# Graph layer: six column tiles instead of five, two of them copied one superstep ahead, with another order in VectorE's step

## The diff under test

Six tiles of a superstep come from the column copy instead of five, so that GpSimd fetches 59 instead of 60; the two new ones belong to group 3 and are copied in the superstep before, and the last superstep has two of them too. VectorE copies ten chunks of 32 columns in a superstep instead of eight, ScalarE fourteen instead of twelve, of which one stands right behind the shift. `here` gets two buffers and is made one group earlier than M; the step of VectorE runs in another order. The sync queue fetches its tile, stores, loads and lists in another order.

```diff
     SP_TILE = (8, GT - 1)
-    COL_TILES = ((7, GT - 2), (7, GT - 1), (9, GT - 1), (10, GT - 2), (10, GT - 1))
+    COL_TILES = ((3, GT - 2), (3, GT - 1), (7, GT - 2), (7, GT - 1), (9, GT - 1), (10, GT - 1))
     OFF_POOL = (SP_TILE,) + COL_TILES
     ROW_B = 4 * D
     LOADS = 32
     CHUNKS = P // LOADS
 
 
-    DVE_TILES, ACT_TILES = (0, 3), (1, 2, 4)
-    DVE_STEPS = tuple((n,) for n in range(8))
-    DVE_CHUNKS = [(i, c) for i in DVE_TILES for c in range(CHUNKS)]
-    ACT_CHUNKS = [(i, c) for i in ACT_TILES for c in range(CHUNKS)]
-    TURNS = ((6, (0, 1)), (8, (2,)), (10, (3, 4)))
+    AHEAD_ACT, AHEAD_DVE, FULL_DVE, FULL_ACT, SHARED, LAST_ACT = range(len(COL_TILES))
+    EARLY = (AHEAD_ACT, AHEAD_DVE)
+    DVE_CHUNKS = [(FULL_DVE, c) for c in range(CHUNKS)] + [(SHARED, c) for c in range(CHUNKS // 2)]
+    ACT_CHUNKS = [(SHARED, c) for c in range(CHUNKS // 2, CHUNKS)] + [
+        (i, c) for i in (FULL_ACT, LAST_ACT) for c in range(CHUNKS)]
+    DVE_STEPS = (0, 1, 2, 3, 4, 5)
+    AHEAD_STEPS = (6, 7, 8, 10)
+    TURNS = ((2, (AHEAD_ACT, AHEAD_DVE)), (6, (FULL_DVE, FULL_ACT)), (8, (SHARED,)), (10, (LAST_ACT,)))
     NEV = len(TURNS)
     NCT = len(COL_TILES)
     FUSE = 3
     NDC, NAC = len(DVE_CHUNKS), len(ACT_CHUNKS)
+    HALF_P = P // 2
     assert sorted(i for _, tiles in TURNS for i in tiles) == list(range(NCT))
+    assert NDC == len(DVE_STEPS) and len(AHEAD_STEPS) == CHUNKS and all(COL_TILES[i][0] < LAST_G - 1 for i in EARLY)
...
-        here = sb("here", [P, GT, WIN])
+        here = sb("here", [P, 2, GT, WIN])
...
             if isinstance(s, int) and s == S_LAST:
-                return tiles_in(LAST_G, j) if j < LAST_G else 0
+                return tiles_in(LAST_G, j) - len([1 for i in EARLY if j == COL_TILES[i][0]]) if j < LAST_G else 0
...
+        def with_turn(s, n):
+
+            return with_columns(s) or (n == 0 and isinstance(s, int) and s == S_LAST)
+
+        def copies_ahead(s):
+
+            return not isinstance(s, int) or BUILD <= s < S_LAST
...
+                def superstep(s, more):
+
+                    list_rows(s)
+                    hold(sp, s_agg, s * SG - SG + (SP_TILE[0] + 1))
+                    hold(sp, s_rnow, (s - COL0) * 16 + 16)
+                    fetch_rows(s, 0, LOADS)
+                    store_and_load(1, s - 1)
+                    fetch_rows(s, LOADS, 3 * LOADS)
+                    hold(sp, s_aheadd, (s - COL0) * CHUNKS + CHUNKS)
+                    hold(sp, s_aheada, (s - COL0) * CHUNKS + CHUNKS)
+                    list_ahead(s + 1)
+                    fetch_rows(s, 3 * LOADS, P)
+                    store_and_load(0, s)
+                    if more:
+                        hold(sp, s_cold, (s - COL0) * NDC + NDC)
+                        hold(sp, s_cola, (s - COL0) * NAC + NAC)
+                        list_columns(s + 1)
...
+                if s == BUILD:
+                    act.wait_ge(s_hTe, BLOCKS)
+                    copy_ahead(s, 0, CHUNKS)
                 shift(s)
 
             def superstep(s, after):
@@ -973,21 +1045,24 @@
                 copy_columns(s, 0, 2)
                 act_copy_h(act, 0, s - 1, P)
                 act_copy_h(act, 1, s - 1, P)
-                copy_columns(s, 2, 8)
+                copy_columns(s, 2, 7)
                 stage_half(s, 0, GT, after)
                 act_gelu(act, 0, s - 1, P)
+                copy_columns(s, 7, 8)
+                act_std(act, 0, s - 1, P)
                 copy_columns(s, 8, 9)
-                act_std(act, 0, s - 1, P)
-                copy_columns(s, 9, 10)
                 act_affine(act, 0, s - 1, P, True)
+                copy_columns(s, 9, NAC)
                 act_gelu(act, 1, s - 1, P)
-                copy_columns(s, 10, 11)
+                copy_ahead(s, 0, 1)
                 act_std(act, 1, s - 1, P)
-                copy_columns(s, 11, NAC)
+                copy_ahead(s, 1, 2)
                 act_affine(act, 1, s - 1, P, True)
+                copy_ahead(s, 2, 3)
                 if after > GT:
                     stage_half(s, GT, SG, after)
                 shift(s)
+                copy_ahead(s, 3, CHUNKS)
...
-            def make_M(s, j):
+            def make_here(s, j):
 
                 g = s * SG + j
-                if not (isinstance(s, int) and s == 0 and j == 0):
-                    dve.wait_ge(s_M, g)
-                nc.vector.tensor_tensor(here[:, :, :],
+                if not (isinstance(s, int) and s == 0 and j < 2):
+                    dve.wait_ge(s_M, g if j == 0 else g - 1)
+                nc.vector.tensor_tensor(here[:, j % 2, :, :],
                                         dloc[:, bass.ds(g, 1), :].rearrange("p a t -> p (a t)")
                                         .unsqueeze(2).to_broadcast([P, GT, WIN]),
                                         w_win.unsqueeze(1).to_broadcast([P, GT, WIN]),
                                         ALU.is_equal).then_inc(s_here, 1)
+
+            def make_M(s, j):
+
+                g = s * SG + j
                 if j == 0:
                     hold(dve, s_coef, s * 3 + 3)
                 if not (isinstance(s, int) and s == 0 and j < MS):
                     hold(dve, s_agg, g - 1 if j < 2 else g - 2)
                 dve.wait_ge(s_here, g + 1)
                 nc.vector.tensor_tensor(M[:, j % MS, :, :, :],
-                                        here[:, :, :].unsqueeze(2).to_broadcast([P, GT, NB, WIN]),
+                                        here[:, j % 2, :, :].unsqueeze(2).to_broadcast([P, GT, NB, WIN]),
...
-            def load_list(s, n):
-
-                if n == 0:
-                    hold(dve, s_colsd, (s - COL0) * (16 * len(DVE_TILES)) + 16 * len(DVE_TILES))
+            def load_list(s, j):
+
+                if with_columns(s) and j in DVE_STEPS:
+                    n = DVE_STEPS.index(j)
+                    if n == 0:
+                        hold(dve, s_colsd, (s - COL0) * 32 + 32)
+                    listed = col_dve[0:1, n * LOADS:(n + 1) * LOADS]
+                elif copies_ahead(s) and j in AHEAD_STEPS:
+                    n = AHEAD_STEPS.index(j)
+                    if n == 0:
+                        if isinstance(s, int):
+                            dve.wait_ge(s_hTe, BLOCKS)
+                        hold(dve, s_nextd, (s - COL0) * 16 + 32)
+                    listed = next_dve[0:1, n * LOADS:(n + 1) * LOADS]
+                else:
+                    return None
                 _, at = nc.values_load_multi_w_load_instructions(
-                    col_dve[0:1, n * LOADS:(n + 1) * LOADS], engines=[mybir.EngineType.DVE], min_val=0, max_val=N - 1,
+                    listed, engines=[mybir.EngineType.DVE], min_val=0, max_val=N - 1,
                     skip_runtime_bounds_check_because="the copy that uses it checks its own bounds")
                 return at
 
-            def copy_columns(n, at):
-
-                i, c = DVE_CHUNKS[n]
+            def copy_columns(j, at):
+
+                if at is None:
+                    return
+                i, c = DVE_CHUNKS[DVE_STEPS.index(j)] if j in DVE_STEPS else (AHEAD_DVE, AHEAD_STEPS.index(j))
...
                 for j in range(groups):
-                    if with_columns(s):
-                        keep_rows(s, j)
+                    keep_rows(s, j)
                     if first and 0 < j:
                         if j + 2 < SG:
                             row_statistics(j + 2)
                         if j + 1 < SG:
                             row_scales(j + 1, bn_steps(min(j + 2, SG - 1)) + (2 if j + 2 < SG else 4))
                         flush(s, j - 1, off[j - 1])
+                    if not first and j:
+                        flush(s, j, off[j])
                     if j + 2 < groups:
                         make_M(s, j + 2)
                     elif groups == SG and j == SG - 2:
                         coefficients(s + 1)
+                        if not first:
+                            make_M(s + 1, 0)
+                    elif groups == SG and not first:
+                        make_M(s + 1, 1)
                     if first and j == SG - 1:
                         make_M(s + 1, 0)
                         flush(s, j, off[j])
-                    chunks = DVE_STEPS[j] if with_columns(s) and j < len(DVE_STEPS) else ()
-                    listed = load_list(s, chunks[0]) if chunks else None
-                    if chunks and j == 0:
-                        copy_columns(chunks[0], listed)
-                    if not first:
+                    if j + 3 < groups:
+                        make_here(s, j + 3)
+                    elif groups == SG:
+                        make_here(s + 1, j + 3 - SG)
+                    listed = load_list(s, j)
+                    if j == 0:
+                        copy_columns(j, listed)
+                    if not first and j == 0:
                         flush(s, j, off[j])
-                        if groups == SG and j == SG - 2:
```

(104 more changed lines are left out.)

## The program it belongs to

```python
h = jnp.maximum(_layernorm(x, axis=-1), 0.0)
W = jnp.einsum('rb,bio->rio', comp, basis)
h_all = jnp.einsum('ni,rio->nro', h, W)
msgs = h_all[src, edge_types]
agg = jax.ops.segment_sum(msgs, dst, num_segments=6250)
rgcn_out = agg + h @ loop_w + h_bias
g = jax.nn.gelu(rgcn_out + h, approximate=False)
# row mean mu and variance var of g
out = x + (g - mu) * jax.lax.rsqrt(var + LN_EPS) * ln_gamma + ln_beta
```

## Baseline

| quantity | value |
|---|---|
| median of 3 runs | 1890.5 us (1890.44 to 1890.95) |
| profiled execution, its own time | 1891.36 us |
| span of the profiled execution | 1889.6 us |
| GpSimd busy (1508 instructions) | 1407.9 us, 75% |
| TensorE busy | 1263.9 us, 67% |
| VectorE busy | 1190.4 us, 63% |
| ScalarE busy | 1183.9 us, 63% |
| mean granted TensorE clock | 0.836 |

### Profiler output for the unedited kernel

How to read it: one execution, slowest core, us unless ns; L and a number is a source line. 1 busy time by engine, 2 the same in 40 slices (tenths; PEclk the granted TensorE clock), 3 DMA queues, 4 the chain that set the end, 5 groups by cost and what they waited for, 6 DMA issues and landing times.

```text
span 1889.6 us, 49626 instructions
## 1 busy us (share of the span) xinstructions
PE 1263.9 (67%) x7975; PEld 1163.5 (62%) x7975; DVE 1190.4 (63%) x7020; ACT 1183.9 (63%) x8668; POOL 1407.9 (75%) x1508
## 2 busy tenths in 40 slices
PE   2386786768567576676685666666866867667566
PEld 1375575657557566566575666655756757666566
DVE  6974156566676566666666766766667666666663
ACT  4743337567576676685675766765857667667562
POOL 7777777777777777777777777777777777777773
PEclk9997798779788788787897887877878788788788
DMA  9734643443444444434434444434344444443441
GB/s 336 252 107 146 203 123 110 124 124 108 124 117 117 124 116 117 125 109 124 124 109 125 116 116 124 117 117 124 108 124 116 117 124 116 117 125 108 124 123 55
DMA packets 114705, 242.46 MB, mean 128 GB/s; under 512 B 30295, under 2 KB 64866, under 8 KB 114448
## 3 DMA queue, kind: packets, MB, share of 16 engines
q0 software_dynamic: 71312, 194.78, 35.8%
q1 hardware_dynamic: 41876, 39.06, 6.6%
q10 hardware_dynamic: 1260, 6.40, 0.8%
HBM read 227.31 MB, written 12.81 MB: 127 GB/s over the span
## 4 chain that ended last, share of the span: by engine, by line
ACT 26%; POOL 23%; issue 18%; PE 11%; DVE 10%; ACTq 4%; SPq 3%; DMA 3%; DVEq 1%; POOLq 0%
POOL gath L591 23%; ACT early L946 19%; PE p_sum L710 9%; ACTq L938 3%; DVE typ_comp L1141 2%; ACT L831 2%; SPq L510 2%; DVE early L1281 2%; ACT acc L915 1%; PE p_out L660 1%; DMA early<-h_table 1%; DMA gath<-h_table,src_now 1%; ACT L827 1%; DVEq L1268 1%; DVE M L1165 1%
## 5 line engine op out<-in xcount | busy, mean ns | idle before, releaser
L591 POOL DMA_INDIRECT gath<-h_table,src_now x1420 | 1342.3, 945 | 432.7 <-issue 427.2
L710 PE MATMUL p_sum<-M,gath 128*128 128x128 f32 x6400 | 928.4, 314 | 458.7 <-DMA gath<-h_table,src_now 129.8
L710 PEld LDWEIGHTS p_sum<-M,gath 128*128 128x128 f32 x6400 | 901.1, 228 | 492.5 <-issue 397.6
L946 ACT COPY early<-hT 128x2 f32 x8064 | 786.7, 190 | 217.1 <-issue 216.5
L1281 DVE TENSOR_TENSOR early<-hT,p_wide 128x2 f32<-128x2 f32 x5376 | 408.4, 153 | 49.5 <-issue 46.8
L1260 DVE TENSOR_TENSOR acc<-acc,p_sum 128x256 f32 x269 | 113.1, 421 | 461.9 <-PE p_sum L710 262.2
L1165 DVE TENSOR_TENSOR M<-here,p_wide 128x768 f32<-128x768 f32 x269 | 256.5, 954 | 9.2
L915 ACT COPY acc<-acc 128x2048 f32<-128x2048 f32 x24 | 45.6, 1901 | 255.3 <-DVE acc L1260 255.3
L660 PE MATMUL p_out<-basis_sb,acc 128*128 128x256 f32 (+1 forms) x784 | 183.9, 389 | 5.5 <-DVE acc L1260 5.2
L660 PEld LDWEIGHTS p_out<-basis_sb,acc 128*128 128x128 f32 (+1 forms) x784 | 152.5, 195 | 30.4 <-issue 7.4
L1155 DVE TENSOR_TENSOR here<-dloc,p_wide 128x192 f32<-128x192 f32 x269 | 94.3, 350 | 32.2 <-issue 31.3
(11 more groups left out here) (111 smaller groups left out, 618.3 us busy)
## 6 DMA issues: line engine op xcount, KB each, us to landing
gath<-h_table SPq DMA_DIRECT2D x2688, 1.0 KB
gath<-h_table,src_now POOLq DMA_INDIRECT x1420
hT<-in_x SPq DMA_DIRECT2D x8, 768.0 KB, 10.4
h_table<-hT ACTq DMA_DIRECT2D x8, 768.0 KB, 7.5
x_nt<-in_x SPq DMA_DIRECT2D x48, 128.0 KB
h_nt<-h_table SPq DMA_DIRECT2D x48, 128.0 KB
early<-h_table SPq DMA_DIRECT2D x48, 128.0 KB, 3.6
out<-y_nt SPq DMA_DIRECT2D x48, 128.0 KB, 2.6
```

The lines of the kernel that those rows point to most:

```text
L591: pool.indirect_dma_start(to, None, table, bass.IndirectOffsetOnAxis(ap=index, axis=0)).then_inc(semaphore, 16)
L710: last = nc.tensor.matmul(p_sum[j % MS][:, half * P:(half + 1) * P], rows_at(s, j)[:, t, half * P:(half + 1) * P], M[:, j % MS, t, :, :].r ...
L946: done = nc.scalar.copy(gT[i][:, :, e:e + 1], hT[:, :, bass.ds(at[k], 1)])
```

## Forecast, written ahead of the run

It took GpSimd's gathers (75.0 us a superstep) and a second ring of 74.2 us as bounds; 1890.5 less 28.75 for gathers plus 16 given back by the ring made about 1877, predicted as 1876 us, range 1860 to 1916.

## On the chip

The kernel now needs 7.4% more time.

The changed kernel takes 2030.2 us (median of 4 runs, 2027.1 to 2032.6), the kernel before 1890.6 us: ratio 1.0739, 95% interval 1.0726 to 1.0751, so it is slower by 139.6 us. The span of its profiled execution is 2030.8 us against 1889.6.

A forecast was written before the change was run, and what follows sets the result against it.

The forecast's parts named there:

- the ring of VectorE and ScalarE: Chain of waits from one group 10 to the next, beside GpSimd's gathers; forecast to go from 74.2 to about 75 us.
- 23 gathers fewer: On GpSimd: one gather less in each of 21 supersteps, two in the last, at 1.25 us each; saves 28.75 us.
- A second ring of 74.2 us: Shift, ScalarE's chunks to the second root, VectorE's rest of the superstep, group 10, flush, next shift: 74.2 us of waits.
- a chunk of 2.4 us more and a root 1 us sooner: Around the second root: together they put the ring at about 75 us, giving back 0.8 us over 20 supersteps, about 16.
- hidden list loads pay for them: On VectorE: hiding half or more of each chunk's 1.4 us exposed list loading pays for the added chunks.
- ScalarE reaches the second root about 1 us sooner: On ScalarE ahead of the second root: arrival about 1 us sooner, its list loads standing behind table loads.
- Two chunks more fit on ScalarE: On ScalarE: 7.9 us more per superstep fits into its 11.7 us wait at the shift.
- VectorE's chunk of step 8 adds 2.4 us: Behind the second root: one added VectorE chunk lengthens the second ring by 2.4 us.
- half or more of its 1.4 us is hidden: VectorE's list load: flush, M and here queued ahead of it hide at least half of about 1.4 us exposed per chunk.
- Up to 5 us for the four chunks: Ahead of the first column superstep: four chunks cost up to 5 us more, partly absorbed by the shorter last superstep.
- The worst case: No VectorE list loading hidden, group 10 slow at 5.40 us: ring near 76.7, time about 1920 us; slower overall given 0.36.

## Afterwards

### Why the prediction was wrong: the ring of VectorE and ScalarE grew in three legs, not in one

The prediction was 1876 us, 1860 to 1916, with 0.58 on faster. The kernel took 2030.2 us against 1890.6.

The main cause is VectorE's two added chunks of column copies in steps 8 and 10 of a superstep's eleven, on a ring that had no room: shift of `acc`, column chunks, first gelu, second root, coefficients, group 10, flush, next shift. With those two chunks left out the changed kernel took 1910.5 us, 119.7 us of the 139.6, and its period fell from 81.0 to 75.1 us, though it still fetched one tile less per superstep by GpSimd and ScalarE still copied 14 chunks.

Step by step:

- *GpSimd issues a gather every 1.25 us and bounds the superstep at 75.0 us; 23 gathers fewer are worth 28.75 us.* The count is right (1420 to 1397) and the price too. But GpSimd gave way at once: its waits for TensorE in ten supersteps went from 2.1 to 77.9 us.
- *A second ring of 74.2 us stands beside it.* Right, and it was the most useful number of the profile; the mean period before, 74.6 us, lies between the two. It also says that with an unlengthened ring at most 0.8 of the 1.25 us could have been gained. With VectorE's two chunks out the period was 75.1 us, not GpSimd's 73.75.
- *With a chunk of 2.4 us more and a root 1 us sooner the second ring goes to about 75 us, which gives back 0.8 us in each of 20 supersteps, 16 us.* The sum does not follow from its own terms. 74.2 + 2.4 - 1 is 75.6, which is 1.85 us above GpSimd's 73.75 and not 0.8, and that gives back 37 us: about 1899 us, slower and not faster. Even a ring of 75.0 would have given back 25 us. The measured ring went to 81.0.
- *From the shift to the second root the ring is ScalarE's chunks alone; VectorE's added chunks cost nothing there, as hidden list loads pay for them.* This step failed. VectorE's chunk of step 10, with its list load, stands right behind the flush that the shift waits for. The sum that the first gelu needs moved from 34.35 to 40.51 us after the shift, past ScalarE's arrival at 39.2, and the gelu to 40.97 (+1.7). With the chunk of step 10 alone left out the gelu was at 39.25 and the kernel took 1967.2 us. A wait for TensorE has its part: in the changed kernel the flush of group 3 waits 0.6 to 1.3 us for it in every superstep, where before the list load of that step stood. At one of these waits TensorE had stood still for 7.78 us, and its 24 matmuls then took 5.07 us at a granted clock of 0.56, while 24 later ones took 2.84 us.
- *ScalarE reaches the second root about 1 us sooner, its list loads hidden behind table loads.* This failed in sign: first gelu to second root went from 19.62 to 22.05 us, and together with the leg before it the root came 4.2 us later. The list load stands in ScalarE's program behind the wait for VectorE that belongs to the gelu or root, and no table load hides it if VectorE is late. In all the programs here the copies behind the first gelu, and those behind the first root, start 2.12 us or more after the end of VectorE's instruction that was waited for, and 2.13 to 2.16 us after it (medians) wherever it came late. Before, VectorE's sum ended 4.5 us ahead of the first gelu: table load, gelu, copies without a gap,

```profile
985.80 1.28 ACT L827 ACT_TABLE_LOAD   x1
987.09 0.42 ACT L827 ACTIVATE z_nt<-z_nt 128x256 f32<-128x256 f32 x1
987.48 3.12 ACT L946 COPY early<-hT 128x2 f32 x32
```

  after, the sum ended at 974.07, the gelu waits for it, and the load behind the gelu stands open for 1.70 us.

```profile
971.10 1.28 ACT L885 ACT_TABLE_LOAD   x1
974.11 0.42 ACT L885 ACTIVATE z_nt<-z_nt 128x256 f32<-128x256 f32 x1 [1.72 <-DVE z_nt L1137]
976.23 3.13 ACT L1000 COPY dstT<-hT 128x2 f32 x32 [1.70 <-issue]
```

  ScalarE need not wait for this. With the tiles alone the sum ended 0.09 us (median) ahead of the gelu, the gelu stood at 39.28 as before, and the load was open for 1.64 us all the same. So VectorE's sum had not 4.5 us to spare but 2.7 before the first list load behind it came into the open.
- *Two chunks more fit on ScalarE, since it waits 11.7 us at the shift.* Failed for one of the two: the added chunk between the two gelus is on the ring once VectorE is late. With one chunk fewer ahead of the second gelu and one more behind the second root, nothing left out, the kernel took 1990.6 us.
- *VectorE's chunk of step 8 adds 2.4 us behind the second root.* Right: that leg grew by 2.9 us. With the chunk of step 8 alone left out it shrank by 2.3 us and the kernel took 1949.0 us; another 1.3 us came off the first leg there, traced in part to idle time between VectorE's instructions and in part to TensorE's clock in group 3.
- *With flush, M and here queued ahead of the list load, half or more of its 1.4 us is hidden.* Failed in size: the idle time that a list load leaves is 1.14 us in most steps where it was 1.43, so about 0.3 us, which is no more than the 0.35 us of `here`. In step 10 the new order even uncovers a load that the wait for group 10 had covered. The new order of VectorE alone, on the kernel with five tiles, took 1906.9 us against 1890.6, but there TensorE waited some 11 us in each superstep for the tile of the sync queue, a wait that the trace of the changed kernel does not show. The tiles alone, with VectorE's old order, took 2000.8 us.
- *Up to 5 us for the four chunks ahead of the first column superstep, in part absorbed by the shorter last one.* Too small: the shift of superstep 3 came 11.3 us later, with the tiles alone 7.5, and the stretch behind the last shift grew by 2.2 us.
- *At worst no list load is hidden and group 10 is slow on an idle TensorE; the ring is then near 76.7 us and the time about 1920 us.* The worst case counted one chunk on the ring out of the three that were on it (VectorE's of steps 8 and 10, ScalarE's between the gelus), and the range followed it.

Cut the other way, 110 of the 139.6 us come with the tiles and 29 with VectorE's order on top of them. What stays open: why idle time of some tenths of a microsecond between VectorE's instructions differs between programs whose work there is the same, and what the sync queue's new order is worth, which no run changed by itself.

The Trainium skill, "Perfetto Trace Analysis", section "Sequencer Loop", says that an engine's sequencer puts engine instructions into a queue and reads on, while it carries out control instructions itself. The rows of ScalarE agree: the list load runs behind a table load and a gelu that are under way (no gap at 987.48), and shows its length where the release of the wait ahead of it came late (1.70 us at 976.23).

### What to carry to other kernels

When the engine that bounds the kernel has a ring beside it of almost the same length (75.0 against 74.2 us here), work taken from the bound pays at most the difference, and each piece added must be placed against every leg of the ring, on each engine, not against the idle total: ScalarE's 11.7 us of waiting at the shift looked like room for two chunks and was in the wrong place. Ask of each leg which engine arrives last and by how little: VectorE's sum ended 4.5 us before the first gelu, only 2.7 of them free of the list load behind that gelu, and the chunk put ahead of the sum, with its list load and the reordering, used 6.2. A register load behind a wait starts when the wait ends, so count its length from there. Put register loads ahead of a wait that the engine has anyway.

### What the runs showed of the hardware

A list load of 32 registers costs ScalarE 1.0 us between two chunks of copies. Behind the first gelu it is open for nothing where VectorE's sum ended 4.5 us ahead of the gelu, and for 1.64 to 1.70 us where the sum ended 0.04 to 0.09 us ahead, whether the profile shows a wait of ScalarE (changed kernel, 1.7 us) or none (tiles alone). From the end of VectorE's instruction to the first copy there are 2.15 to 2.16 us (medians) in these late cases, and 2.13 to 2.16 behind the first root. On VectorE a load behind M and the early `here` stays open for 1.14 us in most steps where it was 1.43 us behind M, and for none where it stands ahead of a wait of 5 us.

TensorE was at the lower clock ahead of group 10 in one superstep after the change and rose inside it; windows of the changed kernel (us, busy of PE, PEld, DVE, ACT, POOL, granted clock, DMA share, GB/s):

```profile
1003.00:1008.00 5.00, 0.00 (x0) 0.00 (x0) 4.55 (x6) 1.67 (x18) 2.85 (x4) 0.50 0.40 110
1008.40:1013.00 4.60, 4.53 (x27) 4.54 (x28) 0.00 (x0) 0.00 (x0) 0.00 (x0) 0.65 0.28 86
1013.00:1018.00 5.00, 5.00 (x48) 5.00 (x47) 3.58 (x28) 4.43 (x3) 3.37 (x4) 1.00 0.24 66
```

0.50 is the 1.2 GHz level and 1.00 the 2.4 GHz one. TensorE had done nothing in the 5 us before, since group 10 waits for VectorE's `keep_rows`, and the 24 matmuls of the group took 4.43 us, while VectorE, ScalarE and GpSimd stood still.
